# Self-attention block: the low part of a weight chunk written by GpSimd as two half-chunk subtractions

## What was changed

In the loop over the groups GpSimd no longer subtracts a chunk in one instruction of 128 x 2048. It issues two of 128 x 1024. The first waits for a new semaphore, `first_half`, which ScalarE raises when it has rounded the first half of the chunk; the second waits for `h_ready` as before, and it alone raises `l_ready`. The place of `copy_group` among GpSimd's work stays. ScalarE's and TensorE's orders of work, and the low part of chunk `FF0`, stay as they are.

```diff
-        h_ready, l_ready = sem("h_ready"), sem("l_ready")
+        h_ready, l_ready, first_half = sem("h_ready"), sem("l_ready"), sem("first_half")
...
+            def low_in_halves(g, w):
+                for half in range(2):
+                    at = slice(half * KT // 2, (half + 1) * KT // 2)
+                    if half == 0:
+                        pool.wait_ge(first_half, 2 * g + w + 1)
+                    else:
+                        pool.wait_ge(h_ready, 2 * g + SQ0 + 3 + w)
+                    ins = nc.gpsimd.tensor_tensor(l_ring[w][:, at, :], f_ring[w][:, at, :],
+                                                  h_ring[w][:, at, :].bitcast(F32), ALU.subtract)
+                    if half == 1:
+                        ins.then_inc(l_ready, 1)
+
             copy_group(0)
             with pool.Fori(0, NKV - 1) as g:
-                low_part(2 * g + SQ0 + 2, 0)
+                low_in_halves(g, 0)
                 copy_group(g + 1)
-                low_part(2 * g + SQ0 + 3, 1)
+                low_in_halves(g, 1)
             low_part(FF0, 2)
...
                 at = slice(half * KT // 2, (half + 1) * KT // 2)
                 ins = nc.scalar.copy(h_ring[w][:, at, :], f_ring[w][:, at, :])
-                if half == 1:
-                    ins.then_inc(h_ready, 1)
+                ins.then_inc(h_ready if half == 1 else first_half, 1)
```

## The program it belongs to

```
x = x + cross_attention(layernorm(x), ctx)       # 256 tokens, 4096 context rows, 16 heads
x = x + self_attention(layernorm(x), weight_qkv, weight_proj)
x = x + ffn(layernorm(x), w_gate_up, w_down)

def self_attention(x, weight_qkv, weight_proj):  # NH = 16 heads, NKV = 4 groups of 4, D = 128
    qkv = einsum('bsh,ph->bsp', x, weight_qkv).reshape(b, s, NKV, GROUP)
    q, k, v = ...                                # 4 query heads share one k and one v
    scores = einsum('bsgqd,btgd->bgqst', q, k) * scale
    scores = where(causal, scores, finfo.min)
    out = einsum('bgqst,btgd->bsgqd', softmax(scores), v)
    return einsum('bse,he->bsh', out.reshape(b, s, NH * D), weight_proj)
```

## Baseline

| what | before |
|---|---|
| time, median of 3 runs | 602.35 us (602.3 to 602.77) |
| time of the profiled execution | 602.53 us |
| span of the profile | 600.5 us |
| TensorE matmul busy | 585.7 us (98%) |
| VectorE busy | 384.6 us (64%) |
| ScalarE busy | 301.7 us (50%) |
| GpSimd busy | 266.9 us (44%), 142 instructions |
| granted TensorE clock | 1.00 |

### One profiled run, no edit

One profiled execution on the slowest core, in us unless ns is written; L12 is line 12 of the kernel. 1 busy time (PEld: TensorE's weight loads), 2 busy tenths in 40 slices (PEclk: granted clock), 3 DMA queues, 4 the chain that ended last, 5 costly groups with the idle time before them and its releaser, 6 DMA issues.

```text
span 600.5 us, 12582 instructions
## 1 busy us (share of the span) xinstructions
PE 585.7 (98%) x4269; PEld 469.8 (78%) x4270; DVE 384.6 (64%) x688; ACT 301.7 (50%) x439; POOL 266.9 (44%) x142
## 2 busy tenths in 40 slices
PE   8999999999999999999999999999999999999997
PEld 7888888888887667666776676766898889799996
DVE  4999430340434888888888888897664235475562
ACT  3544233233233566556666655565368677645441
POOL 0000933113124888788888888870103644400000
PEclk9999999999999999999999999999999999999999
DMA  8865734524638654545554555500142224245410
GB/s 289 328 229 189 221 126 168 198 95 166 191 125 270 201 166 153 180 156 169 160 153 153 158 169 161 155 38 1 35 176 72 86 106 160 83 199 211 159 50 36
DMA packets 34223, 92.20 MB, mean 154 GB/s; under 512 B 6928, under 2 KB 11024, under 8 KB 30480
## 3 DMA queue, kind: packets, MB, share of 16 engines
q1 hardware_dynamic: 32944, 89.68, 45.2%
q10 hardware_dynamic: 1248, 2.10, 0.9%
HBM read 65.02 MB, written 18.35 MB: 139 GB/s over the span
## 4 chain that ended last, share of the span: by engine, by line
PE 86%; ACT 4%; DVE 4%; issue 2%; POOL 2%; DMA 1%; ACTq 0%; POOLq 0%; SPq 0%; DVEq 0%
PE ps L348 16%; PE ps L349 15%; PE ps L350 15%; PE ps L1578 10%; PE ps L1566 10%; PE ps L1440 9%; PE ps L1592 3%; ACT p_ring L785 3%; POOL l_ring L680 2%; PE ps L1544 1%; DVE m_part L1067 1%; PE ps L1649 1%; DMA f_ring<-stream 1%; PE ps L1458 1%; PE ps L1532 1%
## 5 line engine op out<-in xcount | busy, mean ns | idle before, releaser
L1067 DVE TENSOR_REDUCE m_part<-ps 128x1 f32<-128x512 f32 x240 | 150.8, 683 | 20.5 <-PE ps L1440 20.2
L785 ACT ACTIVATE p_ring<-ps 128x1024 f32<-128x1024 f32 x128 | 124.5, 1022 | 69.2 <-PE ps L1578 28.7
L634 POOL TENSOR_TENSOR p_sum<-p_sum,p_ring 128x1024 f32<-128x1024 f32 x42 | 100.1, 2383 | 3.7
L1566 PEld LDWEIGHTS ps<-q_stack,k_stack 98*128 98x128 f32 x512 | 75.0, 189 | 16.3 <-ACT p_ring L785 6.6
L1566 PE MATMUL ps<-q_stack,k_stack 98*128 98x256 f32 x512 | 85.2, 289 | 1.3
L1440 PE MATMUL ps<-k_stack,q_max 96*128 96x512 f32 x240 | 85.5, 417 | 0.1
L609 POOL TENSOR_TENSOR v_all<-v_all,bv_row 128x512 f32 (+1 forms) x32 | 41.7, 1320 | 74.8 <-ACT v_all L747 74.3
L1578 PE MATMUL ps<-p_ring,v_head 128*32 128x256 f32 x960 | 64.6, 383 | 0.0
L1026 DVE SCALAR_TENSOR_TENSOR kl_buf<-ps,biases,kh_buf 128x512 fp32r<-128x512 f32 x32 | 23.7, 749 | 56.0 <-ACT kh_buf L735 55.6
L348 PE MATMUL ps<-xt_h,h_ring 128*128 128x256 f32 x200 | 57.0, 285 | 1.8 <-POOL l_ring L680 1.8
L321 DVE TENSOR_TENSOR l_ring<-f_ring,h_ring 128x2048 fp32r<-128x2048 f32 x22 | 50.2, 2288 | 12.5 <-ACT h_ring L317 12.5
(11 more groups left out here) (225 smaller groups left out, 1168.1 us busy)
## 6 DMA issues: line engine op xcount, KB each, us to landing
f_ring<-stream SPq DMA_DIRECT2D x29, 1024.0 KB, 4.9
k_stack<-kh_scratch SPq DMA_DIRECT2D x128, 128.0 KB, 2.6
kh_scratch<-kh_buf SPq DMA_DIRECT2D x32, 256.0 KB, 5.7
kl_scratch<-kl_buf SPq DMA_DIRECT2D x32, 256.0 KB, 6.1
k_stack<-kl_scratch SPq DMA_DIRECT2D x64, 128.0 KB, 2.6
v_head<-v_all SPq DMA_DIRECT2D x16, 512.0 KB, 2.9
v_all<-stream SPq DMA_DIRECT2D x4, 256.0 KB, 4.7
f_ring<-stream SPq DMA_DIRECT2D x4, 256.0 KB, 5.8
```

The source lines that it names most:

```text
L634: nc.gpsimd.tensor_tensor(p_sum[:, p, :], p_ring[:, 0, :] if n == 0 else p_sum[:, p, :], p_pair[:] if c == 3 else p_ring[:, c % 4, :], ALU ...
L785: nc.scalar.activation(p_ring[:, c % 4, :], ps[:, 2 * (c % 2):2 * (c % 2) + 2, :].rearrange("p b n -> p (b n)"), ACT.Exp, scale=XSCALE).th ...
L1067: nc.vector.reduce_max(m_part[:, j // NT, j % NT:j % NT + 1], maximum_bank(j), AX.X).then_inc(max_read, 1)
L1566: last = nc.tensor.matmul(ps[:, 2 * (c % 2) + k // 2, (k % 2) * N:(k % 2 + 1) * N], k_stack[p][0:SPLIT_ROWS + MAX_ROWS, at128(4 * c + k)], ...
```

## Expected

TensorE was taken to bound the stage, nearly always fed. At most 1.8 us of waits leaves its path, less 0.2 us coming back: 602.35 - 1.6 = 600.75 us, in a range of 600.2 to 602.1 us.

## Timing with the edit

Change in run time: -0.38%.

| | before | after |
|---|---|---|
| time, median | 602.38 us (602.3 to 602.77, 6 runs) | 600.17 us (599.97 to 600.48, 6 runs) |
| ratio after / before | | 0.9962, 95% interval 0.9949 to 0.9975 |
| span of the profile | 600.5 us | 598.1 us |

The change made the kernel faster by 0.38%, or 2.2 us. The forecast was 600.75 us, in a range that began at 600.2 us.

The account below looks back on a forecast made before the run.

Parts of the forecast that it names:

- The two waits of TensorE are all that the change can remove: TensorE in the loop: GpSimd's low part held it up only twice, 1.8 us in all; the other four held nothing up.
- The first half runs right behind the copy of the values, and the low part is done about 1.9 us sooner: GpSimd, query weights: first half starts at 464.7 us, halves end at about 467.1 and 469.5 us, 1.9 us earlier.
- TensorE's wait goes whole, with 1 us to spare: Before the query matmuls: TensorE reaches its wait at about 470.55 us, after the low part's end at about 469.5.
- At most 1.8 us leaves TensorE's path: Upper limit of the gain: TensorE's two idle times before the query matmuls, 0.97 and about 0.8 us.
- 0.2 us come back, since TensorE runs into its waits for the low part of the probabilities: Deduction of 0.2 us: TensorE runs ahead of ScalarE and VectorE, having already waited 1.6 us for the probabilities' low part.
- The way to the other side: Probabilities' rounding and subtraction set the group's pace, lengthened by GpSimd's subtraction: about 602.6 us; slower overall had chance 0.04.

## Looking back

### Why the prediction named the right cause and sized it too small

The change lets GpSimd subtract the first half of a weight chunk while ScalarE has yet to round the second half. It was forecast at 600.75 us, 1.6 us faster, within 600.2 to 602.1 us. It measured 600.17 us against 602.38, ratio 0.9962 (0.9949 to 0.9975): faster, as forecast, but 0.03 us outside the range.

**The main cause of the outcome** is that TensorE no longer stops for the low part of the query weights, once in each of the two middle groups. In the kernel before, GpSimd ended that low part at 471.38 us, and TensorE, through with its projection, started the first query matmul at 471.52; after, GpSimd ended at 469.30 and TensorE started at 470.30 without a stop. From the attention's first waiting transposition to the first transposition behind it, the traces show 73.99 us before and 71.72 after, 2.27 us less. With halves for the query weights alone that stretch was 71.72 us again (time 600.43 us); with halves for the projection weights alone, 73.98 us (602.60 us); with two halves that both start after the second rounding, 74.27 us (602.70 us).

Point by point:

- *The two waits of TensorE are all that the change can remove.* Right. The waits on GpSimd's low part were listed twice before and not at all after, and halves for the query weights alone brought the whole gain.
- *The first half runs right behind the copy of the values, and the low part is done about 1.9 us sooner.* Right: counted from the start of the copy of the low values it ended after 5.12 us instead of 7.10, 2.0 us sooner, and the halves took 4.76 us together where 4.8 was forecast. That GpSimd's work does not grow is not quite so: the halves took 0.18 us more than the one instruction, which cost nothing where GpSimd has a lead. With both halves behind the second rounding TensorE's stops grew by 0.14 and 0.18 us.
- *TensorE's wait goes whole, with 1 us to spare.* Right. The lead was 1.0 us, of which TensorE's start after GpSimd's end takes 0.14. With a delay of 0.90 us put between the halves the stretch grew by only 0.27 us; with 1.70 us it grew by 1.86.
- *At most 1.8 us leaves TensorE's path.* **This is the term that was mis-sized**; it measured 2.23 us by the starts of the matmuls and 2.27 by the stretch. The forecast took the idle time that the profile lists in front of the two query matmuls, 0.97 and 0.80 us, for all that TensorE loses. These rows count idle time from the modelled end of the last matmul. That matmul, of 512 columns, is listed as 0.39 us long, but in a full stream the next one starts 0.23 us after it. So TensorE loses 0.15 to 0.16 us in front of each listed wait that the row doesn't hold, and 0.07 to 0.08 behind it, as the second matmul after a stop comes 0.19 to 0.20 us after the first instead of 0.12. That is 0.23 us for each wait and 0.46 for two, on top of 1.77. "At most" was false: the idle time of a row for TensorE was a floor, and not a ceiling.
- *0.2 us come back, since TensorE runs into its waits for the low part of the probabilities.* Wrong, and the second term that failed: these waits were 1.6 us before and 1.5 after. While ScalarE waited for TensorE's query matmuls, it had time to spare: its wait for them fell from 4.9 to 2.6 us in the stage, and nothing moved to TensorE. The term should have been 0. The deduction had no row behind it that showed ScalarE or VectorE as the pace of that part.
- *The way to the other side: the rounding and subtraction of the probabilities take the whole microsecond, and GpSimd's subtraction under them lengthens them.* It did not happen, by the same rows; VectorE's subtraction for the probabilities took 0.56 us before and after.

With 2.23 us in place of 1.8 and nothing taken back the sum is 602.35 - 2.23 = 600.12 us, against 600.17 measured. Both errors made the gain too small, by about 0.43 and 0.2 us. The rest, about 0.1 us of the 2.4 us by which the span of the profile fell, lies ahead of the measured stretch, whose start in the seven traces differs by more than that (452.75 to 453.23 us).

The Trainium skill's page Perfetto Trace Analysis, section Tensor Engine Instruction (MATMUL, LD_WEIGHTS), says that a matmul's end in the profile is estimated, from the size of the instruction and a delay of SBUF, and not observed. This case fits that: matmuls of 512 columns are listed as 0.39 us and start 0.23 us apart. The Trainium skill's page TensorE: Matmul & The Clock Gate, section Step-by-step: what each phase is for, says that the drain of one matmul overlaps the filling of the next, so a stream is faster than the latency of its parts; the overlap of 0.16 us here goes the same way. No run here tells how much of the 0.16 us is true overlap and how much the modelled end.

### What to carry to other kernels

Size a wait of TensorE by the starts of its matmuls: the distance across the stop less the distance at the same place in a full stream, plus the longer distance behind it. Here the row of idle time was short by 0.23 us for each stop, and a stop that cost 0.11 us (0.04 in front of the matmul and 0.07 behind it) was not listed at all. When a late producer is split so that its first part starts early, look for which consumer really stops for it; here one of two chunks brought all the gain, and the lead beyond TensorE's need was worth nothing: 0.90 us of it could be taken away for 0.27 us in two groups.

### What the runs showed of the hardware

- TensorE's restart after a stop: the first matmul started 0.14 us after GpSimd's end (471.38 to 471.52 us), was listed at 0.35 to 0.36 us instead of 0.28, and the second followed after 0.19 to 0.20 us instead of 0.12. The granted clock was 1.00 (the level of 2.4 GHz) from 445 to 525 us, before and after, so the clock had no part in it.
- GpSimd's subtraction of two operands, per partition: 2048 values 4.60 us and 1024 values 2.40 with fp32r output, 640 values 1.55 and 256 values 0.74 with float32 output. Two halves cost 4.76 us together, so a split in two costs about 0.16 us. A wait of GpSimd for its own instruction before cost another 0.16 us.
